# A graph layer and a two-of-eight expert layer on one core: the first routing chunk goes from 16 to 24 tiles, and six stages become four

## The chip, the cores and the metric

The kernel runs on one core of a Trainium2 chip. A core has TensorE (PE: matmuls and transposes into PSUM), VectorE (DVE), ScalarE (ACT), GpSimd (POOL) and SyncE (SP, which only issues transfers). Each engine works through its own list of instructions in order; they wait for each other through semaphores. The time is that of one launch on the device, in microseconds. The runs of the kernel before took 478.13 us in the median of three (477.9 to 480.83).

## The reference

The input x has 128 x 64 x 128 values, that is 8192 rows of 128.

```python
x = x + gnn(layernorm(x), adj, W1, b1, g1, be1, W2, b2, g2, be2)
x = x + ffn(layernorm(x), router_w, w1, w2, w3)

def gnn(f, A, ...):                      # batchnorm over all 8192 rows
    A_hat = normalised(A + eye)          # 64 x 64
    h = relu(batchnorm(einsum('nm,bmd->bnd', A_hat, f) @ W1.T + b1, g1, be1))   # 256 wide
    return batchnorm(h @ W2.T + b2, g2, be2)

def ffn(x, ...):                         # 8 experts, hidden width 341
    probs = softmax(x @ router_w.T)
    p, idx = top_k(probs, 2); p = p / sum(p)
    y_e = (silu(x @ w1_e.T) * (x @ w3_e.T)) @ w2_e.T
    return sum over the two chosen e of p_e * y_e
```

The kernel computes just the two experts that each row has chosen.

## The kernel before

A tile is 128 rows, so there are 64 tiles; a group is four tiles, so there are 16 groups. The graph layer runs first, up to about 98 us of the profiled execution. What follows has three parts.

**The loop over groups** (98 to 133 us). For group g TensorE transposes the graph layer's output back to rows (`back_to_rows`, L883), two groups ahead. The sum with x makes the new rows: VectorE does it from PSUM for some groups (`sums`, L624), and for groups `SUM0` to `SUM1 - 1` ScalarE copies the transposed block to a buffer of two places (`gx_out`, L426) and GpSimd adds it (L336). TensorE then transposes the new rows (`x_cols`, L892), ScalarE copies them (`xT_out`, L432), and TensorE multiplies by the router (`logits`, L900). VectorE takes the statistics of each tile (`row_stats`, L629).

**Routing** is done in chunks of tiles, `CHUNKS`. `route(c)` on VectorE picks the best two experts (eleven statements, L645 to L655, each waiting for the one before), finishes the rows' scale, waits for TensorE's `ranks(c)` (matmuls that count within a tile and over the tiles), runs two scans (L673) and gets each row's place in an expert's list (L677, semaphore `placed`). `route_end` makes places and gates ready (semaphore `routed`, L693). ScalarE does the roots and exponentials between. Its function tables are loaded by hand around each chunk (L443): in the loop behind group `G0 - 1` and `G0 + 2`, where `G0` is the number of groups in the first chunk. TensorE's `ranks(0)` stands in its loop behind group `G0 + 2`, and two short runs of matmuls whose result is not used (L932) in groups `G0` and `G0 + 3`. The scratch of the first chunk's selection, three arrays, is in PSUM (`sel0`), that of the second in SBUF (`selx`).

GpSimd then scatters each tile's rows (134 values) to `list1`, by expert, with an indirect DMA (L340).

**The expert slots.** The lists are read in slots of 128 rows of one expert. Pass 1 has `FIRST` = 71 slots and handles each row's first expert, pass 2 the next 71 its second. A slot is loaded by SyncE into one of 40 ring places (L265, L267), scaled by ScalarE in pass 1 (`z_rows`), transposed (L949), multiplied by w1 and w3 (`h13`, L963), gated (L479, L799), transposed (`hT`, L970), multiplied by w2 (`y`, L978), and added to the ring by VectorE (`y_add`, L805). GpSimd writes the ring place out: in pass 1 to `list2` by an indirect DMA (L347), in pass 2 to the output (L353). GpSimd's order is fixed: all its sums, all 64 tiles, the wait for the pads of list2 (`padded2`), 71 writes to list2, 71 writes to the output.

TensorE begins pass 1 when both chunks are placed. Between the passes it runs 18 matmuls whose result is not used (`warm(4, 18)`, L850), and pass 2's loads wait until the last 40 slots of pass 1 are written.

**Stages.** Pass 1 can start on full slots before all tiles are scattered. When `STAGE_ENDS[s]` tiles are in list1, `DUE[s]` slots are sure to be full: seven less than the tiles, and all 71 at the last stage. VectorE makes each stage's table (`table`, four steps, semaphore `tabled`): the first stage's in the loop over groups, the others between slots from slot `STAGE_AT[k]` on. SyncE walks through the stages: it waits for a table and for the tiles (`sent`), reads four list positions at a time (L239) and issues the loads. Ahead of the last stage it writes the pads, blank rows behind each expert's list in both lists (`pads`, L249).

## Time and profile before

| what | us |
|---|---|
| median of three runs | 478.13 (477.9 to 480.83) |
| profiled execution | 479.13 |
| its span | 477.3 |
| mean granted TensorE clock | 0.958 |
| busy: PE, DVE, ACT, POOL | 428.4, 295.4, 271.2, 269.9 |

The profile is one execution taken by the hardware profiler. Times in it are from the span's start. The granted clock is a share of 2.4 GHz, so 0.50 is 1.2 GHz. An engine's timeline merges like instructions that follow each other into one row; the bracket at its end gives the idle time before it and what ended it. The chain of waits follows the work that ended last back from the end.

### The profile page before, as it was taken

How to read it: one execution, taken by the hardware profiler on the slowest of the kernel's cores; microseconds unless marked ns; L12 is line 12 of the kernel's file. 1: busy time of each engine (PE TensorE's matmuls, PEld its weight loads, DVE VectorE, ACT ScalarE, POOL GpSimd, SP SyncE). 2: the span in 40 equal slices, each digit the busy share in tenths (PEclk: the TensorE clock that was granted, in tenths of full speed). 3: DMA queues.
4: the chain of work that ended last, by engine and by line, in shares of the span. 5: the costliest groups of instructions: out<-in, count | busy, mean ns of one | idle time of the engine just before them, and what ended most of it. 6: DMA issues, size and time to landing. Idle time of an engine off the chain costs nothing.

```text
span 477.3 us, 10220 instructions
## 1 busy us (share of the span) xinstructions
PE 428.4 (90%) x2907; PEld 383.7 (80%) x2907; DVE 295.4 (62%) x899; ACT 271.2 (57%) x655; POOL 269.9 (57%) x302
## 2 busy tenths in 40 slices
PE   0899989999914999999999999959999999999992
PEld 0666644489812999999999999849999999999992
DVE  5779648877599576776755555305555555555551
ACT  2588779269612567666666666205555555555551
POOL 3999753004770777772777777732444444454443
PEclk9999989999956799999999999989999999999997
DMA  7800242000012134366555322236773331010110
GB/s 208 250 9 1 83 125 74 0 2 0 30 53 63 47 83 111 95 159 122 160 155 155 129 90 94 89 100 187 200 200 104 102 91 37 24 35 31 33 34 12
DMA packets 38498, 42.74 MB, mean 90 GB/s; under 512 B 6896, under 2 KB 31519, under 8 KB 38449
## 3 DMA queue, kind: packets, MB, share of 16 engines
q1 hardware_dynamic: 30720, 24.92, 21.0%
q0 software_dynamic: 7728, 17.19, 10.5%
q8 instruction: 28, 0.46, 0.4%
q14 instruction: 22, 0.17, 0.1%
HBM read 23.08 MB, written 20.39 MB: 91 GB/s over the span
## 4 chain that ended last, share of the span: by engine, by line
PE 77%; DVE 9%; POOL 4%; ACT 3%; issue 3%; DMA 2%; SPq 0%; POOLq 0%; ACTq 0%; DVEq 0%
PE ps L963 27%; PE ps L978 18%; PE ps L970 9%; PE ps L845 6%; PE ps L866 5%; PE ps L949 4%; PE ps L837 3%; POOL list L347 2%; DVE st L629 2%; PE ps L872 1%; PE ps L850 1%; POOL arena L321 1%; DMA big<-list 1%; PE ps L900 1%; POOL rows L336 1%
## 5 line engine op out<-in xcount | busy, mean ns | idle before, releaser
L799 DVE TENSOR_TENSOR big<-ps,big 128x341 f32<-128x341 f32 x142 | 72.9, 513 | 104.5 <-ACT big L479 103.4
L963 PE MATMUL ps<-w13s,zTh 128*128 x568 | 127.2, 346 | 0.0
L479 ACT ACTIVATE big<-ps 128x341 f32<-128x341 f32 x142 | 64.5, 454 | 96.0 <-PE ps L963 95.3
L353 POOL DMA_INDIRECT out_rows<-big x71 | 69.7, 982 | 86.7 <-DVE big L805 79.1
L978 PE MATMUL ps<-w2s,hTs 114*128 (+1 forms) x852 | 118.5, 275 | 0.2
L978 PEld LDWEIGHTS ps<-w2s,hTs 114*128 114x128 f32 (+1 forms) x852 | 106.2, 191 | 0.6 <-issue 0.6
L963 PEld LDWEIGHTS ps<-w13s,zTh 128*128 128x128 f32 x568 | 90.5, 196 | 0.2
L347 POOL DMA_INDIRECT list<-big x71 | 70.0, 985 | 28.8 <-issue 18.9
L340 POOL DMA_INDIRECT list<-rows,place x64 | 61.5, 962 | 30.9 <-issue 18.8
L970 PE MATMUL ps<-ident,big 128*114 128x128 f32 x426 | 70.4, 274 | 0.2
L483 ACT ACTIVATE hTs<-ps 114x384 f32<-114x384 f32 x142 | 69.0, 486 | 2.0 <-PE ps L970 2.0
L963 PE MATMUL ps<-w13s,zTl 128*128 x284 | 68.9, 324 | 0.0
L475 ACT ACTIVATE zTh<-ps 128x128 fp32r<-128x128 f32 x142 | 39.3, 277 | 38.6 <-PE ps L949 38.6
L795 DVE TENSOR_TENSOR zTl<-ps,zTh 128x128 fp32r<-128x128 f32 x142 | 41.3, 291 | 27.3 <-ACT zTh L475 18.7
L970 PEld LDWEIGHTS ps<-ident,big 128*114 128x114 f32 x426 | 54.0, 136 | 4.0 <-DVE big L799 0.8
L805 DVE SCALAR_TENSOR_TENSOR big<-ps,big 128x128 f32<-128x128 f32 x142 | 49.8, 350 | 3.5 <-PE ps L978 3.3
L963 PEld LDWEIGHTS ps<-w13s,zTl 128*128 128x128 f32 x284 | 49.9, 192 | 0.0
L949 PE MATMUL ps<-ident,big 128*128 128x128 f32 x142 | 40.3, 284 | 10.3 <-DVE zTl L795 4.3
L321 POOL TENSOR_SCALAR arena<-rows,mean,rstd 128x128 f32<-128x128 f32 x48 | 37.3, 791 | 8.2 <-DVE rows L580 8.2
L470 ACT ACTIVATE big<-big 128x128 f32<-128x128 f32 x71 | 35.0, 494 | 2.5 <-DMA big<-list 2.5
L949 PEld LDWEIGHTS ps<-ident,big 128*128 128x128 f32 x142 | 20.6, 145 | 12.0 <-issue 7.0
L845 PE MATMUL ps<-aggT,gw1s 128*128 128x512 f32 x64 | 29.9, 593 | 0.0
(162 smaller groups left out, 481.4 us busy)
## 6 DMA issues: line engine op xcount, KB each, us to landing
big<-list SPq DMA_DIRECT2D x71, 131.0 KB, 2.3
big<-list SPq DMA_DIRECT2D x71, 67.0 KB, 2.1
st<-w_t SPq DMA_DIRECT2D x8, 341.0 KB, 6.2
list<-blank SPq DMA_DIRECT2D x9, 131.0 KB, 5.0
list<-big POOLq DMA_INDIRECT x71, 2.6
out_rows<-big POOLq DMA_INDIRECT x71, 2.3
list<-rows,place POOLq DMA_INDIRECT x64, 2.4
w2s<-w_t SPq DMA_DIRECT2D x8, 114.0 KB
```

The lines of the kernel that those rows point to most:

```text
L340: gp.indirect_dma_start(list1, bass.IndirectOffsetOnAxis(place1[:, t:t + 1], 0), rows[:, t, :], None).then_inc(sent[sum(t >= n for n in ST ...
L347: gp.indirect_dma_start(list2, bass.IndirectOffsetOnAxis(ring[:, i, PLACE:PLACE + 1].bitcast(i32), 0), ring[:, i, :], None, bounds_check=E ...
L353: gp.indirect_dma_start(out, bass.IndirectOffsetOnAxis(ring[:, i, HOME:HOME + 1].bitcast(i32), 0), ring[:, i, 0:C], None, bounds_check=TOK ...
L479: S.activation(sil[:, g % 2, :], ps13[g % 2][:, 0:HF], ACT.Silu).then_inc(silu_ok, 1)
L483: S.activation(hTs[:, g % 2, :], psh, ACT.Copy).then_inc(hT_ok, 1)
L799: V.tensor_tensor(hsl[:, g % 2, 0:HF], ps13[g % 2][:, HF:2 * HF], sil[:, g % 2, :], ALU.mult).then_inc(h_ok, 1)
L805: V.scalar_tensor_tensor(ring[:, i, 0:C], psy[g % 2], ring[:, i, gate:gate + 1], ring[:, i, 0:C], ALU.mult, ALU.add).then_inc(y_ev, 1)
L845: mm(psH[b][:, h, :], gw1s[:, h * P:(h + 1) * P], aggT[:, b, :], start=True, stop=True).then_inc(hid_mm, 1)
L949: nc.tensor.transpose(psz, ring[:, i, ROW1:ROW2], ident[:, :]).then_inc(zT_mm, 1)
L963: ins = mm(o, z[:, b, :], w13_at(e, part, c0, n), start=st, stop=sp_)
L970: ins = nc.tensor.transpose(psh[:, j * P:(j + 1) * P], hsl[:, g % 2, j * KC:(j + 1) * KC], ident[:, :])
L978: ins = mm(psy[g % 2], hTs[0:k, g % 2, j * P:(j + 1) * P], w2_at(e, j, k), start=(j == 0), stop=(j == 2))
```

## The change

The first chunk has 24 tiles and the second 40. There are four stages, which end at tiles 16, 28, 44 and 64, so `DUE` goes from 9, 13, 19, 27, 39, 71 to 9, 21, 37, 71. GpSimd sums ten groups (4 to 13) in place of eight. `G0` is 6 in place of 4; the first root and table load stand one group nearer to it, the exponentials, the unused matmuls one group further. The first chunk's selection keeps two scratch arrays in PSUM and takes the third from SBUF. The later tables are made from slots 2, 8 and 18.

```diff
--- before.py
+++ after.py
@@ -19,8 +19,8 @@
 
 
 
-CHUNKS = (16, 48)
-STAGE_ENDS = (16, 20, 26, 34, 46, 64)
+CHUNKS = (24, 40)
+STAGE_ENDS = (16, 28, 44, 64)
 STAGES = len(STAGE_ENDS)
 CAP = TOK + P
 CS = CAP // P
@@ -142,7 +142,7 @@
         psX = [ps[:, b, :] for b in (3, 4)]
         psL = [ps[:, b, :] for b in (5, 2)]
         n0 = E * CHUNKS[0]
-        sel0 = [ps[:, 5, (k + 1) * n0:(k + 2) * n0] for k in range(3)]
+        sel0 = [ps[:, 5, n0:2 * n0], ps[:, 5, 0:n0]]
         psR = [6 * 512, 7 * 512 - E * CHUNKS[1]]
         psC = [7 * 512, 512 - E * (CHUNKS[1] + 1)]
         ps13 = [flat[:, 1024 * b + PAD:1024 * b + PAD + 2 * HF] for b in (0, 1)]
@@ -188,7 +188,7 @@
             return (0, FIRST) if g < FIRST else (FIRST, NI)
 
 
-        SUM0, SUM1 = 4, 12
+        SUM0, SUM1 = 4, 14
 
         def on_pool(g):
             return SUM0 <= g < SUM1
@@ -453,10 +453,10 @@
                     gx_out(g + 2)
                 if g + AHEAD < GR:
                     bn_apply(g + AHEAD)
-                if g == G0 - 1:
+                if g == G0:
                     root(slice(0, CHUNKS[0]))
                     table_of(ACT.Exp, 0)
-                if g == G0 + 2:
+                if g == G0 + 3:
                     exps(0)
                     table_of(ACT.Sqrt, 1)
             root(slice(CHUNKS[0], T))
@@ -631,7 +631,7 @@
 
             def route(c):
                 t0, nt = chunk0[c], CHUNKS[c]
-                d, key, pf = sel0 if c == 0 else selx
+                d, key, pf = [*sel0, selx[2]] if c == 0 else selx
                 n, m = E * nt, E * (nt + 1)
                 tiles = slice(t0, t0 + nt)
                 te = lambda a: a[:, 0:n].rearrange("p (t e) -> p t e", e=E)
@@ -744,33 +744,40 @@
                 n0 = DUE[s - 1] if s else 0
                 table(step, n0, DUE[s] - n0, runs[0:1, 0, :, t], lane[:, 0, :], s == STAGES - 1)
 
+            counted_in = {}
+
+            def stage_table(step, s):
+
+                n0 = DUE[s - 1] if s else 0
+                c = int(STAGE_ENDS[s] > CHUNKS[0])
+                table(step, n0, DUE[s] - n0, counted_in[c][0:1, 0, :, STAGE_ENDS[s] - chunk0[c]], lane[:, 0, :],
+                      s == STAGES - 1)
+
             G0 = CHUNKS[0] // GT
             sums(0)
-            for g in range(1, G0):
+            for g in range(1, SUM0):
                 sums(g)
                 row_stats(g - 1)
-            row_stats(G0 - 1).then_inc(stat_ok, 1)
+            for g in range(SUM0 - 1, G0):
+                ins = row_stats(g)
+            ins.then_inc(stat_ok, 1)
             stats(1)
             ln_stats(slice(0, CHUNKS[0]))
             runs = route(0)
             route_end(0, 0)
             route_end(0, 1)
-            first = runs[0:1, 0, :, CHUNKS[0]]
-            late = range(SUM1, GR)
-            for k, g in enumerate(late):
+            counted_in[0] = runs
+            for k, g in enumerate(range(SUM1, GR)):
                 sums(g)
-                if k < 2:
-                    table(2 * k, 0, DUE[0], first, lane[:, 0, :], False)
-                    table(2 * k + 1, 0, DUE[0], first, lane[:, 0, :], False)
-                else:
-                    row_stats(G0 + 2 * k - 4)
-                    row_stats(G0 + 2 * k - 3)
-            for g in range(G0 + 4, GR):
+                stage_table(2 * k, 0)
+                stage_table(2 * k + 1, 0)
+            for g in range(G0, GR):
                 ins = row_stats(g)
             ins.then_inc(stat_ok, 1)
             stats(1)
             ln_stats(slice(CHUNKS[0], T))
             runs = route(1)
+            counted_in[1] = runs
             route_end(1, 0)
             route_end(1, 1)
             with nc.allow_low_precision(reason="places are whole numbers below 2**24"):
@@ -778,15 +785,13 @@
                               runs[0:1, :, :, CHUNKS[1]]).then_inc(counted, 1)
 
             STEPS = 4
-            STAGE_AT = (2, 6, 10, 16, 24)
+            STAGE_AT = (2, 8, 18)
 
             def between(g):
 
                 for k, g0 in enumerate(STAGE_AT):
                     if g0 <= g < g0 + STEPS:
-                        a, b = DUE[k], DUE[k + 1]
-                        table(g - g0, a, b - a, runs[0:1, 0, :, STAGE_ENDS[k + 1] - CHUNKS[0]], lane[:, 0, :],
-                              k + 1 == STAGES - 1)
+                        stage_table(g - g0, k + 1)
                 if 32 <= g < 32 + STEPS:
                     table(g - 32, FIRST, FIRST, runs[0:1, 1, :, CHUNKS[1]], lane[:, 6, :], True)
 
@@ -927,7 +932,7 @@
                     logits(g - 1)
                 if g + 2 < GR:
                     back_to_rows(g + 2)
-                if g in (G0, G0 + 3):
+                if g in (G0 + 1, G0 + 4):
                     for _ in range(5):
                         mm(ps[:, 2, 3 * P:], ident[:, :], ident[:, :], start=True, stop=True)
                 if g == G0 + 2:
```

GpSimd's list behind the graph layer, before:

```order
L336 TENSOR_TENSOR rows<-rows,st 128x4x128 [waits gx_ev,consts]
L336 TENSOR_TENSOR rows<-rows,st 128x4x128 [waits gx_ev] x7
L340 DMA list<-rows,place 66688x134 [waits routed]
L340 DMA list<-rows,place 66688x134 x15
L340 DMA list<-rows,place 66688x134 [waits routed]
L340 DMA list<-rows,place 66688x134 x47
L347 DMA list<-big 66688x262 [waits y_ev,padded2]
L347 DMA list<-big 66688x262 [waits y_ev] x70
L353 DMA out_rows<-big 8192x128 [waits y_ev] x71
```

and now:

```order
L336 TENSOR_TENSOR rows<-rows,st 128x4x128 [waits gx_ev,consts]
L336 TENSOR_TENSOR rows<-rows,st 128x4x128 [waits gx_ev] x9
L340 DMA list<-rows,place 66688x134 [waits routed]
L340 DMA list<-rows,place 66688x134 x23
L340 DMA list<-rows,place 66688x134 [waits routed]
L340 DMA list<-rows,place 66688x134 x39
L347 DMA list<-big 66688x262 [waits y_ev,padded2]
L347 DMA list<-big 66688x262 [waits y_ev] x70
L353 DMA out_rows<-big 8192x128 [waits y_ev] x71
```

Two sums (L336) and eight scatters (L340) have moved ahead of the wait for the second routing (the second row with `routed`); the writes to list2 and the output are the same in number.

VectorE's list at the end of the first stage's table (its third and fourth step are L724 to L738), before (L624 is a sum of a group, L629 a tile's statistics):

```order
L736 TENSOR_TENSOR arena<-arena 1x8 [waits dseq]
L738 MEMSET arena 1x1 [waits dseq]
L624 TENSOR_TENSOR rows<-ps,rows 128x4x128 [waits outT_mm]
L629 BN_STATS st<-rows 128x6 [waits x2_pool]
L629 BN_STATS st<-rows 128x6 x3
L629 BN_STATS st<-rows 128x6 [waits x2_pool]
L629 BN_STATS st<-rows 128x6 x3
L624 TENSOR_TENSOR rows<-ps,rows 128x4x128 [waits outT_mm]
L629 BN_STATS st<-rows 128x6 [waits x2_pool]
L629 BN_STATS st<-rows 128x6 x3
L629 BN_STATS st<-rows 128x6 [waits x2_pool]
```

and now:

```order
L624 TENSOR_TENSOR rows<-ps,rows 128x4x128 [waits outT_mm]
L724 TENSOR_TENSOR arena<-arena 1x8 [waits dseq]
L725 TENSOR_TENSOR arena<-arena 1x72
L726 TENSOR_REDUCE arena<-arena 1x9
L728 TENSOR_REDUCE arena<-arena 1x9 [waits dseq]
L729 SCALAR_TENSOR_TENSOR arena<-arena,num 1x9 [waits dseq]
L732 TENSOR_SCALAR etab<-arena 1x9 [waits dseq]
L733 TENSOR_SCALAR rtab<-arena 1x9
L736 TENSOR_TENSOR arena<-arena 1x8 [waits dseq]
L738 MEMSET arena 1x1 [waits dseq]
L629 BN_STATS st<-rows 128x6 [waits x2_pool]
L629 BN_STATS st<-rows 128x6 x3
```

Before, two more sums (L624) follow the table, and 48 statistics in all, eight of them between the two sums. Now the last of VectorE's sums stands ahead of the table's last two steps, and 40 statistics follow with no sum between them.

In SyncE's list the 16 pads (L249) stand, before and now, behind the loads of the last stage but one. Before, these loads were 12 and waited for tile 46; now they are 16 and wait for tile 44.

## Rows read from the trace of the kernel before

**Rows 1.** Page, part 1: busy time of each engine (share of the span), xinstructions.

```profile
PE 428.4 (90%) x2907; PEld 383.7 (80%) x2907; DVE 295.4 (62%) x899; ACT 271.2 (57%) x655; POOL 269.9 (57%) x302
```

**Rows 2.** Timeline of TensorE: start us, us, line, output<-input, xcount [idle before <-releaser].

```profile
156.03 1.48 PE L963 MATMUL ps<-w13s,zTh 128*128 x4
...
306.43 8.01 PE L850 MATMUL ps<-gw1s,ident 128*128 128x256 f32 x36 [0.49 <-issue]
318.60 0.45 PE L949 MATMUL ps<-ident,big 128*128 128x128 f32 x1 [4.16 <-DMA big<-list]
...
319.87 1.49 PE L963 MATMUL ps<-w13s,zTh 128*128 x4
...
326.51 0.87 PE L963 MATMUL ps<-w13s,zTh 128*128 x4
...
328.57 0.87 PE L963 MATMUL ps<-w13s,zTh 128*128 x4
```

**Rows 3.** Chain of waits over the change of passes: start us, us, what.

```profile
314.01 2.11 DMA list<-big
...
316.36 2.11 DMA big<-list
```

**Rows 4.** Windows over the change of passes: busy us by engine, then PEclk, DMA share, GB/s.

```profile
318.00:320.00 2.00, 0.70 (x3) 0.44 (x3) 0.29 (x1) 0.28 (x1) 0.00 (x0) 0.50 0.73 202
```

**Rows 5.** Timeline of GpSimd (POOL), the sums, scatters and list2 writes.

```profile
118.61 1.23 POOL L336 TENSOR_TENSOR rows<-rows,st 128x512 f32<-128x512 f32 x1 [2.28 <-ACT st L426]
...
122.55 1.19 POOL L336 TENSOR_TENSOR rows<-rows,st 128x512 f32<-128x512 f32 x1 [1.00 <-ACT st L426]
123.90 1.19 POOL L340 DMA_INDIRECT list<-rows,place  x1 [0.17 <-issue]
...
143.07 0.96 POOL L340 DMA_INDIRECT list<-rows,place  x1 [0.30 <-issue]
155.85 0.96 POOL L340 DMA_INDIRECT list<-rows,place  x1 [11.82 <-DVE rows L693]
...
215.23 0.96 POOL L340 DMA_INDIRECT list<-rows,place  x1 [0.30 <-issue]
223.71 1.00 POOL L347 DMA_INDIRECT list<-big  x1 [7.52 <-DMA list<-blank]
```

**Rows 6.** Timeline of SyncE's queue (SP), runs of DMA issues.

```profile
146.23 5.17 SPq L265 DMA_DIRECT2D big<-list  x9
...
208.65 9.23 SPq L249 DMA_DIRECT2D list<-blank  x16
```

**Rows 7.** Timeline of VectorE, first routing to first slot.

```profile
109.11 0.29 DVE L645 TENSOR_REDUCE sm<-ps 128x16 f32<-128x128 f32 x1 [1.14 <-PE ps L900]
...
113.32 1.07 DVE L533 SCALAR_TENSOR_TENSOR rows<-rt,rows 128x16 f32<-128x16 f32 x1
...
118.60 0.19 DVE L693 TENSOR_TENSOR rows<-sm,rows 128x16 f32<-128x16 f32 x1
...
126.37 0.15 DVE L724 TENSOR_TENSOR arena<-arena 1x8 f32<-1x8 f32 x1
...
127.86 0.06 DVE L738 MEMSET arena<- 1x1 f32 x1
...
130.59 7.80 DVE L629 BATCH_NORM_STATS2 st<-rows 128x6 f32<-128x128 f32 x40
...
139.57 0.55 DVE L645 TENSOR_REDUCE sm<-ps 128x48 f32<-128x384 f32 x1
...
146.95 0.24 DVE L533 SCALAR_TENSOR_TENSOR rows<-rt,rows 128x48 f32<-128x48 f32 x1
...
155.57 0.27 DVE L795 TENSOR_TENSOR zTl<-ps,zTh 128x128 fp32r<-128x128 f32 x1
```

**Rows 8.** Timeline of TensorE, two turns of the loop over groups.

```profile
127.28 0.60 PE L892 MATMUL ps<-ident,rows 128*128 128x128 f32 x4
...
129.00 0.60 PE L892 MATMUL ps<-ident,rows 128*128 128x128 f32 x4
```

## The prediction

> **What bounds the kernel now.** I read the page first: TensorE is busy for 428 of 477.3 us [rows 1], so a gain must come from a hole in its work or from its clock. Then TensorE's timeline from the first expert slot on [rows 2]. The two passes of 71 slots go at 2.06 us a slot (326.51 to 328.57), and between them lies the largest hole behind the start: the 18 fillers end at 306.43 + 8.01 = 314.44, and the first slot of pass 2 starts its expert matmuls only at 319.87. The chain of waits there [rows 3] says why: the write of pass 1's last slot into list2 leaves GpSimd at 314.01 and lands 2.11 later, and the load of pass 2's first slot takes another 2.11 (316.36 to 318.47). GpSimd issued that last write about 7.5 us after TensorE had finished the slot. The window from 318 to 320 there [rows 4] shows a granted clock of 0.50, so TensorE restarts at 1.2 GHz.
>
> Why GpSimd is late stands in its own timeline [rows 5]. It scatters 16 tiles from 123.90 to 144.0, idles 11.8 us for the second routing, scatters 48 tiles from 155.85 to 216.2, and idles 7.5 us until the pads of list2 have landed. From 223.71 on it writes 71 slots without a rest, (314.01 - 223.71) / 70 = 1.29 us each. It never catches up with TensorE, which is why it, and not TensorE, ends pass 1. SyncE's timeline [rows 6] has the cause of the 7.5 us: the pads are issued from 208.65 to 217.88, behind the loads of the last stage but one, and POOL starts 5.8 us behind the last issue.
>
> The start of pass 1 is VectorE's [rows 7]: 40 row statistics to 138.4, the second routing, and the first slot's remainder at 155.57, 0.46 ahead of the first expert matmul (156.03).
>
> **Part by part.** Edits that cost nothing by themselves: the same 64 tiles, 142 slots and loads are processed, and all that vanishes is two stage tables, 16 small VectorE instructions each, that lay beside the slots.
>
> *GpSimd's sums.* Its last two sums start 1.97 us apart on average ((122.55 - 118.61) / 2 [rows 5]). Two more groups: the last starts at 122.55 + 2 x 1.97 = 126.5 and ends at 127.7, so the scatter starts at about 127.8 in place of 123.90. The first routing must be done by then. It waits for the sixth group's logits rather than the fourth's. In the old run the first statement starts at 109.11; two loop turns of 1.7 to 2.0 us later is 112.8 (ScalarE's table load, that stood between the fourth and fifth group, moves behind the seventh). The old routing takes 9.7 us (109.1 to 118.8); at 24 tiles I take 11.3, so it ends at 124.1. Slack 3.7 us. Bounds of the start: 126.5 (the pace of 1.3 us that the sums could have) and 130 (each at 3 us, as with a table load between them); I take 127.8, the pace of the nearest rows.
>
> *The first stage.* It still needs 16 tiles. Tile 16 is issued 19.2 us behind the first (123.90 to 143.07), SyncE's first load starts 3.2 us behind that (146.23 [rows 6]) and takes some 2.3: 127.8 + 19.2 + 3.2 + 2.3 = 152.5. ScalarE's scaling, the transpose and the copy add 1.3: 153.8.
>
> *The second routing.* TensorE's loop turns in 1.72 us (127.28 to 129.00 [rows 8]). Group 13's sum ends at 127.7, so the transposes of group 15 are ready at about 129.5 and VectorE sums it until 130.2. Steps 2 and 3 of the first stage's table now stand behind this sum; they take 1.5 us (126.37 to 127.9 [rows 7]). Then the same 40 statistics, which now start at 131.7 in place of 130.59: + 1.1 us. The routing of 40 tiles is shorter: eleven selection statements go from 0.55 us at 384 columns towards 0.29 at 128, so at 320 each saves 0.065, in sum 0.7. The other 10.7 us of that stretch save 13% (one sixth would be in proportion, and each has a fixed part), 1.4. Together 2.1 us less to the end. Bounds: 0.7 (the selection alone) and 2.9 (all 17.2 us from 138.4 to 155.57 in proportion to 40/48). So the routing ends at 155.57 + 1.1 - 2.1 = 154.6, behind the 153.8 of the first slot's data: the first slot moves from 156.03 to about 155.2. I take - 0.7 us, from - 1.5 to + 1.5.
>
> *GpSimd's queue.* 24 tiles at 1.263 us from 127.8 end at 158.1, past the end of routing 2: the 11.8 us of idling are gone. 40 more end at 208.6 in place of 216.2.
>
> *SyncE's queue and the pads.* These now follow stage 2 (tile 44, slot 36). Tile 44 goes out at 182.1 and has landed by 185.2; its 16 loads at 0.6 us (5.17 / 9 and a table read per four [rows 6]) last until about 197; reads and 16 pad issues (9.2 us) end at about 207, and the first write to list2 starts 5.8 us later, S = 213 in place of 223.7. What hides this: the last write must be issued by 314.4 - 0.7 - 4.6 = 309.1 (4.6 us separate the last issue from the landed load with its transpose start [rows 3]), so S may be as late as 309.1 - 70 x 1.29 = 218.8. Slack 5.8 us. With S = 213 GpSimd catches up at about slot 64 and the end of pass 1 is TensorE's.
>
> *The stages.* Slot g starts at about 156 + 0.5 + 2.06 g. Stage 1 (slots 9 to 20, tile 28) is ready at 165, ahead of its table, which is made in slots 2 to 5 as before; what TensorE loses there (pass 1 ends 0.8 us later than 70 full slots would have it) stays. Stage 2 from slot 21: loads land from 189, wanted by ScalarE two slots ahead, 196. Stage 3 from slot 37: tile 64 landed at 211.7, loads by 216, wanted at 228. Slack 7 and 12 us.
>
> *The change of passes.* The chain would now allow a transpose at 306.4 - 0.7 + 1.0 + 2.1 + 0.2 + 2.1 = 311.1, but the fillers hold TensorE until 313.7. They are what is late next. The first transpose comes at 313.8. Without the 0.7 us of the start that is 314.5 against 318.60: 4.1 us won. Slots at full clock: from the first expert matmul to that of the fourth slot it took 6.64 us (319.87 to 326.51); without the half clock it is 1.06 for a slot without the work of the one before, 1.45 with the transposes of hidden values, and 2.05 for the first whole one: 4.56 in all, an estimate from the slot's 2.06 us. Won: 2.1 us; and 0.2 in the first transpose and copy. No hole larger than about a microsecond remains to lower the clock: the 4.16 us before the first transpose stand in its row.
>
> **A rule against the change.** In the row of the reciprocal root's last statement [rows 7] 128 x 16 elements took 1.07 us; the same statement on 128 x 48 takes 0.24. A GpSimd sum ran beside the long one and none beside the short one. Two more sums and a longer first routing give more such meetings: three of them, 0.85 us each, are 2.5 us, which the 3.7 us of slack in front of the scatter still hold. Only one that falls into the selection holds up TensorE's rank matmuls and with them the loop. The Trainium skill, "SBUF — State Buffer", section "SBUF: two separate sides", says that the port pair which VectorE and GpSimd share is locked for a whole instruction and that the loser waits, among others when a VectorE operation has two SBUF inputs. By that rule the selection's fourth mask, which now reads scratch in SBUF rather than PSUM, is exposed as well, and the sum would come to 471.9 instead of 471.0. The trace agrees, as the 1.07 us shows.
>
> **Sum.** - 0.7 (start) - 4.1 - 2.3 (change of passes) = - 7.1 us. The profiled execution took 479.13 (span 477.3): 472.0. The median of the runs is 1.0 below it, 478.13, so I forecast **471.0**.
>
> **Rivals.**
> 1. *Late first stage* (chance 0.15). The meetings above, or slower sums, put the scatter's start at 130 to 132. Each meeting costs up to 0.85 us; if it hits the selection, TensorE stands in its rank matmuls and the whole loop moves. The first slot then waits for tile 16 rather than for VectorE: start + 1.5 to + 3.5, total 473 to 475. For: the margin is 0.8 us. Against: 3.7 us of slack in the first routing.
> 2. *The clock falls anyway* (0.06). Single transposes and a wait of a microsecond behind the fillers let it drop; 2.1 us stay lost: 473.1. Against: it fell only in the long hole [rows 4].
> 3. *GpSimd still ends pass 1* (0.08). Pads or their landing come more than 5.8 us later than I have them. Each microsecond beyond costs one; at + 8 the hole is back in part and with it the clock: 474 to 477, at the worst 478.
> 4. *Slower* (0.04). Fewer, larger stages: slots 21 to 36 now wait for tile 44 and not tile 34. If its rows land after 192.5, TensorE stands. That happens if the scatter's pitch grows from 1.26 to over 1.43 us a tile ((192.5 - 127.8 - 3.1) / 43); the gain is eaten at 1.60, and 1.71 gives 471.0 + 12.1 = 483. Against: with one exception of 0.2 us every scatter of the old trace keeps 1.26.
>
> Forecast 0.67. One per cent (4.8 us) is about what can be told from no change. **Chances**: faster by over 1% (under 473.35) 0.67 and 0.1 from the rivals, less a little for what I have not seen: 0.76; same 0.19; slower 0.05. **Range**: 468.8 (start - 1.5, and the 0.8 us stall of slot 9 gone) to 475.5 (rival 1, most of rival 3).
>
> **What would show it.** GpSimd's first scatter at about 128, no idling at 158, list2 writes from about 213; SyncE's pads from about 198; VectorE's first remainder at 154.6 and the first expert matmul within 1.5 us of 155.2; in the change of passes fillers followed at once by the transpose, with the granted clock at 1.00; pass 2 as before. It is wrong if the first slot starts after 158, if a hole stays behind the fillers, or if slots 21 or 37 stand.

## The result, and the profile after

The changed kernel takes **475.19 us** in the median of 19 runs; the kernel before took 479.46 beside it on the same chip. The ratio is 0.9917 with an interval of 0.9891 to 0.9944: 4.0 us won (means of 474.66 and 478.63), where 7.1 were forecast. Five slower executions of the kernel before, at 482.66 to 485.51 us, are left out of this ratio, as such ones are of every ratio below, while the medians hold all; without them its median is 478.24, so the base is the 478.13 I started from and the shortfall lies in the change. The 19 runs lie in two groups, nine from 472.3 to 473.44 and ten from 475.19 to 477.94; the profiled execution, 476.41 with a span of 474.6, is of the second group. That matters below: a second profile of the same kernel (x0_after, in the experiments) is of the first.

I cut the span of the profiled execution at the first expert matmuls of the two passes.

| stretch | before | after | moved | forecast |
|---|---|---|---|---|
| start to pass 1's first expert matmul | 156.03 | 158.87 | + 2.84 | - 0.7 |
| from there to pass 2's first | 163.84 | 159.57 | - 4.27 | - 4.1, and 0.2 of the 2.3 |
| from there to the end | 157.43 | 156.16 | - 1.27 | - 2.1 |

So the hole closed as forecast, and the start went the other way. In the other profile, x0_after, the three stretches moved by + 0.40, - 5.21 and - 1.29. The middle one has two parts: pass 1 itself went from 150.40 to 150.66 us (149.72 in x0_after), and from the start of the fillers to the first expert matmul it went from 13.44 to 8.91. TensorE's timeline at the change of passes (start, us, engine, line, operation, count, idle time before and what ended it), which answers to [rows 2]:

```profile
309.53 8.01 PE L855 MATMUL ps<-gw1s,ident 128*128 128x256 f32 x36 [0.44 <-issue]
317.38 0.27 PE L954 MATMUL ps<-ident,big 128*128 128x128 f32 x1
...
318.44 0.89 PE L968 MATMUL ps<-w13s,zTh 128*128 x4
...
319.51 0.87 PE L968 MATMUL ps<-w13s,zTh 128*128 x4
...
321.14 0.87 PE L968 MATMUL ps<-w13s,zTh 128*128 x4
...
322.76 0.51 PE L975 MATMUL ps<-ident,big 128*114 128x128 f32 x3 [0.44 <-issue]
...
323.81 0.87 PE L968 MATMUL ps<-w13s,zTh 128*128 x4
```

The transpose follows the fillers without a gap, and the first four expert matmuls take 0.89 us, which is full speed. The window that held a granted clock of 0.50 before [rows 4] now shows 1.00 (columns as there; the clock is the third number from the right):

```profile
318.00:320.00 2.00, 1.66 (x11) 1.66 (x12) 0.58 (x2) 0.60 (x2) 0.00 (x0) 1.00 0.57 146
```

GpSimd's and SyncE's timelines around the pads, against [rows 5] and [rows 6]:

```profile
219.44 1.00 POOL L347 DMA_INDIRECT list<-big  x1 [5.66 <-DMA list<-blank]
```
```profile
154.68 49.60 SPq L265 DMA_DIRECT2D big<-list  x37
205.04 9.19 SPq L249 DMA_DIRECT2D list<-blank  x16
```

The pads go out at 205.04, 3.6 us sooner than before (208.65) and not the 10.6 I had. Behind its last tile (212.83) GpSimd still idles 5.66 us for them, and its first write to list2 moves from 223.71 to 219.44. That was enough.

Now the start. TensorE's timeline in the loop over groups:

```profile
115.42 1.28 PE L937 MATMUL ps<-ident 128*128 128x128 f32 x10
...
118.27 0.63 PE L888 MATMUL ps<-ident,big 128*128 128x128 f32 x4
...
121.17 1.09 PE L888 MATMUL ps<-ident,big 128*128 128x128 f32 x4
...
125.36 2.21 PE L937 MATMUL ps<-ident 128*128 128x128 f32 x10
```

The same four transposes (L888) take 0.63 us at 118.27 and 1.09 at 121.17; the same ten unused matmuls take 1.28 and 2.21. From about 121 to 127 TensorE ran at half clock, and the windows say it directly:

```profile
118.00:120.00 2.00, 2.00 (x16) 1.58 (x16) 1.86 (x7) 2.00 (x4) 1.43 (x2) 1.00 0.00 0
120.00:122.00 2.00, 2.00 (x14) 2.00 (x13) 1.97 (x6) 0.82 (x2) 0.84 (x1) 0.62 0.00 0
122.00:124.00 2.00, 2.00 (x12) 2.00 (x11) 1.93 (x3) 1.68 (x5) 1.02 (x1) 0.50 0.04 8
124.00:126.00 2.00, 2.00 (x10) 2.00 (x11) 1.86 (x7) 1.99 (x4) 0.17 (x1) 0.50 0.00 0
126.00:128.00 2.00, 2.00 (x15) 2.00 (x14) 0.46 (x2) 1.14 (x2) 1.19 (x1) 0.68 0.00 0
```

TensorE was busy for the whole of each 2 us, the last ahead of the fall too, yet the clock went down. In the profile of before it is 1.00 through all of this loop. What it did to the sums and the scatter shows on GpSimd:

```profile
122.97 1.19 POOL L336 TENSOR_TENSOR rows<-rows,st 128x512 f32<-128x512 f32 x1 [2.13 <-ACT st L426]
126.51 1.19 POOL L336 TENSOR_TENSOR rows<-rows,st 128x512 f32<-128x512 f32 x1 [2.34 <-ACT st L426]
130.00 1.19 POOL L336 TENSOR_TENSOR rows<-rows,st 128x512 f32<-128x512 f32 x1 [2.31 <-ACT st L426]
131.36 1.20 POOL L340 DMA_INDIRECT list<-rows,place  x1 [0.17 <-issue]
```

The last two sums stand 3.5 us apart, not 1.97 as in [rows 5], and the scatter starts at 131.36 in place of 127.8. VectorE waits for the same transposes:

```profile
131.05 0.69 DVE L624 TENSOR_TENSOR rows<-ps,rows 128x512 f32<-128x512 f32 x1 [4.55 <-PE ps L888]
...
135.51 7.60 DVE L629 BATCH_NORM_STATS2 st<-rows 128x6 f32<-128x128 f32 x39
```

Its statistics start at 135.3 in place of 131.7, and the second routing and the first slot follow from there.

### The profile page after: what moved, and what is told of

It is laid out like the page before. It is cut to its first block, busy times and chain, and to the rows that moved or that the text cites. A ratio compares the mean times of both kernels' runs of the same rounds, so it can differ in the third digit from the quotient of the medians.

```text
span 474.6 us, 10190 instructions
## 1 busy us (share of the span) xinstructions
PE 430.3 (91%) x2907; PEld 385.6 (81%) x2907; DVE 294.9 (62%) x865; ACT 272.6 (57%) x657; POOL 274.4 (58%) x304
## 3 DMA queue, kind: packets, MB, share of 16 engines
q0 software_dynamic: 7728, 17.19, 10.6%
## 4 chain that ended last, share of the span: by engine, by line
PE 83%; DVE 8%; ACT 2%; POOL 2%; issue 1%; DMA 1%; SPq 0%; POOLq 0%; ACTq 0%; DVEq 0%
PE ps L968 28%; PE ps L983 19%; PE ps L975 10%; PE ps L850 6%; PE ps L871 5%; PE ps L954 3%; PE ps L842 3%; PE ps L855 3%; PE ps L905 2%; DVE st L629 2%; PE ps L888 1%; PE ps L877 1%; PE ps L897 1%; POOL arena L321 1%; POOL rows L336 1%
## 5 line engine op out<-in xcount | busy, mean ns | idle before, releaser
L340 POOL DMA_INDIRECT list<-rows,place x64 | 63.2, 988 | 19.4 <-issue 19.4
L336 POOL TENSOR_TENSOR rows<-rows,st 128x512 f32<-128x512 f32 x10 | 11.9, 1191 | 38.9 <-ACT st L426 38.9
```

The costliest lines, as they stand in the source:

```text
L340: gp.indirect_dma_start(list1, bass.IndirectOffsetOnAxis(place1[:, t:t + 1], 0), rows[:, t, :], None).then_inc(sent[sum(t >= n for n in ST ...
```

## The experiments

Theory A of the expectations is that the clock in the loop over groups took the missing time, because the unused matmuls moved; C is that the pads' new place alone closes the hole. What else an expectation weighs is told in it. Each ratio is to the kernel before in runs on the same chip (its median there: 478.42 for the first four runs, 478.96 for the next four, 479.51 for the last three).

### x0_after: the changed kernel once more

No edit.

> The changed kernel again, for a second profile. Theory A (TensorE's clock falls in the loop over groups between about 120 and 127 us, and this is most of what the start lost): executions differ by whether it falls. If this profile shows it at 1.00 all the way from 98 to 136 us, the scatter begins near 128 and the first expert matmul near 155.5; if it falls again, near 131.4 and 158.9. Theory B (two more GpSimd sums and the port meetings delay the loop by themselves): the scatter begins at 131 whatever the clock does. Ratio to before 0.992 under both.

Measured: 473.4 us, ratio 0.99 (0.9854 to 0.9945). The profiled execution took 473.01, span 471.2, with a granted clock of 1.00 in the loop up to 132 us (0.87 from 132 to 134, where its last matmuls stand). GpSimd's timeline in it:

```profile
121.97 1.20 POOL L336 TENSOR_TENSOR rows<-rows,st 128x512 f32<-128x512 f32 x1 [1.33 <-ACT st L426]
125.50 1.18 POOL L336 TENSOR_TENSOR rows<-rows,st 128x512 f32<-128x512 f32 x1 [2.34 <-ACT st L426]
127.26 1.18 POOL L336 TENSOR_TENSOR rows<-rows,st 128x512 f32<-128x512 f32 x1 [0.58 <-ACT st L426]
128.61 1.19 POOL L340 DMA_INDIRECT list<-rows,place  x1 [0.17 <-issue]
```

The first expert matmul comes at 156.43, 2.44 sooner than in the other profile of the same kernel. Here, too, the first of the last two sums comes 3.5 us behind the one before it, with the clock up. So two things are separate: the clock (2.4 us, in one of these two executions) and a start of + 0.4 rather than - 0.7 that comes without any fall of it.

### x1_fills: a third run of unused matmuls in the loop

```diff
-                if g in (G0 + 1, G0 + 4):
+                if g in (G0, G0 + 2, G0 + 4):
```

> Changed kernel with three runs of unused matmuls in the loop (groups 6, 8 and 10) in place of two (7 and 10). Theory A: the clock stays at 1.00, the scatter begins at 127.5 to 129 although one more run of 1.1 us stands in the loop, and the first expert matmul comes at about 156; ratio to the changed kernel 0.994 (3 us less). Theory B: one more run only adds, 1 us later than the changed kernel.

Measured: 474.76, ratio 0.9931 (0.9899 to 0.9962). The clock was 1.00 through the loop in its profile, but the first scatter came at 130.02 and the first expert matmul at 157.83: against x0_after the third run costs 1.4 us, about its own 1.3. The gain that A promised did not come in the median. Whether the fall became rarer, 12 runs don't say.

### x4_before_gap: the kernel before, its unused matmuls further apart

```diff
-                if g in (G0, G0 + 3):
+                if g in (G0, G0 + 5):
```

> Kernel before, with the second run of unused matmuls moved from group 7 to group 9, two turns later. Theory A: the stretch without it lets the granted clock fall to 0.50 between 115 and 121 us in the profile, and the loop ends 2 to 4 us later; ratio 1.004 to 1.008. Theory B: the loop keeps its pace, ratio 1.000.

Measured: 481.04, ratio 1.007 (1.0047 to 1.0094). TensorE's windows:

```profile
116.00:118.00 2.00, 1.24 (x8) 1.25 (x9) 1.30 (x7) 1.99 (x6) 0.74 (x1) 0.82 0.00 0
118.00:120.00 2.00, 2.00 (x11) 2.00 (x12) 0.00 (x0) 1.21 (x3) 0.66 (x2) 0.50 0.00 0
```

The clock fell in a stretch of the loop in which the kernel before keeps 1.00, and the first expert matmul comes at 158.19 in place of 156.03. Over 12 runs, moving one run by two groups costs 0.7%, with a window in the profile where the clock went; that speaks for A as a mechanism of this loop. (Here TensorE shows 1.24 us of work in the 2 us in which the clock fell, unlike in the profile after.) It doesn't show that the new placing lets the clock fall in the changed kernel: x0_after has the same placing and kept it, and x3_pads, next, has the old placing and lost it.

### x3_pads: the kernel before, pads ahead of its fourth stage

```diff
-                if s == STAGES - 1:
+                if s == 3:
                     pads()
```

> Kernel before, with one edit: the pads are issued ahead of the loads of the fourth stage rather than the last. No routing change. GpSimd's writes to list2 then begin at about 216.5 in place of 223.7 and end 7.2 us earlier, so pass 2's first transpose follows the fillers at 314.5 (4.1 us won) and the clock does not fall there (1.3 us won, as the changed kernel showed). Both theories on the change of passes: 5.4 us less, ratio 0.989. If instead the number of scatters behind the second routing is what counts, only 0 to 2 us.

Measured: 479.91, ratio 1.0007 (0.9977 to 1.0037). SyncE's timeline:

```profile
189.17 9.07 SPq L249 DMA_DIRECT2D list<-blank  x16
200.03 60.03 SPq L265 DMA_DIRECT2D big<-list  x48
```

In its profile the hole between the passes is closed: fillers at 317.60, the next expert matmul at 326.51, 8.91 behind, as after the change. But this profile doesn't show that the pads closed it. It is one of the slowest executions of this kernel (484.39), with the clock at 0.50 in the loop from about 123 on and the first expert matmul at 162.66, so TensorE itself reached the end of pass 1 11 us later, while the writes to list2 start where they did before (223.71):

```profile
223.15 1.17 POOL L347 DMA_INDIRECT list<-big  x1 [0.30 <-issue]
```

The loads of that stage now stand behind 9 us of pads, and TensorE loses some 3 us within pass 1 (21.24 busy of 24 between 200 and 224). That the gain of one place was given back at the other is the reading that fits a ratio of 1.0007; this run doesn't separate the two. Its loop is that of the kernel before, so the old kernel knows the fall of the clock as well.

### y1_pads1: the kernel before, pads ahead of its second stage

```diff
-                if s == STAGES - 1:
+                if s == 1:
                     pads()
```

> Kernel before, with the pads issued ahead of the second stage's loads, where SyncE stands idle. The run with the pads ahead of the fourth stage closed the hole between the passes but opened one of about 3.3 us within pass 1, since the loads of that stage then came 8 us late. Theory C (GpSimd's end of pass 1 was set by its start at 223.7, and the pads' 7.5 us alone are enough to close the hole): writes to list2 begin at 216.5, no hole within pass 1, first transpose of pass 2 right behind the fillers; 4.1 + 1.3 = 5.4 us less, ratio 0.989. Theory D (only the eight scatters that moved ahead of the second routing do it): ratio 1.000.

Measured: 474.04, ratio 0.9908 (0.9872 to 0.9944). SyncE, GpSimd and TensorE in its profile:

```profile
157.03 9.36 SPq L249 DMA_DIRECT2D list<-blank  x16
170.00 69.07 SPq L265 DMA_DIRECT2D big<-list  x46
```
```profile
216.75 1.00 POOL L347 DMA_INDIRECT list<-big  x1 [0.30 <-issue]
```
```profile
306.03 8.01 PE L850 MATMUL ps<-gw1s,ident 128*128 128x256 f32 x36 [0.54 <-issue]
...
314.94 0.89 PE L963 MATMUL ps<-w13s,zTh 128*128 x4
```

There the pads fall into a pause in which SyncE waits anyway, for the second stage's tiles and for its table, which VectorE ends at 168.87 (168.48 in the kernel before). GpSimd goes from its last tile to list2 without idling, and the hole is gone. One line gives the ratio of the whole change: C holds, and here the start is not late, so nothing but the pads can have closed the hole. With the old chunks and sums the first expert matmul is at 156.24, and 158.70 us lie between the passes' first ones, against 158.63 in x0_after.

### x2_sum8: the changed kernel with eight sums on GpSimd

```diff
-        SUM0, SUM1 = 4, 14
+        SUM0, SUM1 = 4, 12
```

A second edit in this run makes the first stage's table behind the first two of VectorE's four sums, so its last two steps no longer stand behind the last sum.

> Changed kernel with GpSimd summing eight groups (4 to 11) as before and VectorE groups 12 to 15. Theory B (GpSimd's two more sums delay the start): the scatter begins with the routing of 24 tiles, at 126 to 127 in place of 128.6 with the clock up; VectorE is held longer by its own sums, and the second routing ends within 0.5 us of where it did; first expert matmul within 0.5 us of 156.4, ratio to before 0.990. If the port meetings matter for the start, 1 us less. Theory A: the clock decides, and it may fall in this one as well.

Measured: 469.79, ratio 0.9858 (0.9806 to 0.991). VectorE and GpSimd:

```profile
125.62 0.21 DVE L693 TENSOR_TENSOR rows<-sm,rows 128x24 f32<-128x24 f32 x1
125.74 0.68 DVE L624 TENSOR_TENSOR rows<-ps,rows 128x512 f32<-128x512 f32 x1
...
127.40 0.67 DVE L624 TENSOR_TENSOR rows<-ps,rows 128x512 f32<-128x512 f32 x1
...
130.35 0.69 DVE L624 TENSOR_TENSOR rows<-ps,rows 128x512 f32<-128x512 f32 x1 [0.23 <-PE ps L889]
```
```profile
126.12 1.19 POOL L340 DMA_INDIRECT list<-rows,place  x1 [2.63 <-DVE rows L693]
```

And VectorE in x0_after at the same place:

```profile
125.29 0.20 DVE L693 TENSOR_TENSOR rows<-sm,rows 128x24 f32<-128x24 f32 x1
128.72 0.69 DVE L624 TENSOR_TENSOR rows<-ps,rows 128x512 f32<-128x512 f32 x1 [3.22 <-PE ps L888]
...
130.76 0.67 DVE L624 TENSOR_TENSOR rows<-ps,rows 128x512 f32<-128x512 f32 x1
...
132.87 0.29 DVE L629 BATCH_NORM_STATS2 st<-rows 128x6 f32<-128x128 f32 x1
```

and in the kernel before:

```profile
123.59 0.69 DVE L624 TENSOR_TENSOR rows<-ps,rows 128x512 f32<-128x512 f32 x1 [4.80 <-PE ps L883]
```

With ten sums on GpSimd VectorE idles 3.22 us behind the first routing, with nothing to do until group 14. (The kernel before has such a pause too, 4.80 us, but the sums of groups 12 and 13 come behind it, and the table between them.) With eight it goes straight on: group 12, the first half of the table, group 13, the second half, then groups 14 and 15. Its statistics start at 130.96 rather than 132.87. Only 0.4 us of that comes from the last sum, 130.35 rather than 130.76. The other 1.5 us are the table's last two steps, which in x0_after stand between the last sum and the statistics (131.36 to 132.87) and here are over at 129.5. The first expert matmul comes at 154.51, 1.9 us before that of x0_after, and the first scatter at 126.12 rather than 128.61. My expectation, within 0.5 us of 156.4, priced the two sums too low: with the place of the table that came with them they cost the start about 2 us. No run moves the sums and leaves the table where it is.

### x6_six: the changed kernel with six stages

```diff
-STAGE_ENDS = (16, 28, 44, 64)
+STAGE_ENDS = (16, 20, 28, 36, 46, 64)
...
-            STAGE_AT = (2, 8, 18)
+            STAGE_AT = (2, 6, 10, 16, 24)
```

> Changed kernel with six stages (tiles 16, 20, 28, 36, 46, 64) and their tables at slots 2, 6, 10, 16 and 24. The number of stages costs nothing either way: no slot waits for a stage but the tenth, in both. Same time as the changed kernel within 1 us, ratio to before 0.990. A rival: with four stages TensorE stands for a stage within pass 1, then six would be 1 us faster.

Measured: 473.09, ratio 0.9893 (0.9853 to 0.9933), which can't be told from the changed kernel. First expert matmul at 155.92, first write to list2 at 219.69. Four stages in place of six neither win nor cost time that these runs resolve. What they gave is margin: with six the pads, behind the loads of tile 46, go out at 206.89 (202.06 in x0_after), the writes to list2 start 3.9 us later than the 215.80 of x0_after, and pass 2's first load lands 0.33 us behind the fillers, where in x0_after it is not waited for.

### x5_short: the changed kernel with ten fillers in place of 18

```diff
-                    warm(4, 18)
+                    warm(4, 10)
```

> Changed kernel with 10 unused matmuls between the passes in place of 18. If these are what is late next there: they end 3.6 us sooner, the first load of pass 2 lands some 5.5 us behind the end of pass 1's last slot, and the first transpose comes about 2 us sooner; ratio to the changed kernel 0.996. A rival: the hole of 1 to 2 us behind them lowers the clock, which costs 1.3 us again, so 0 to 1 us less.

Measured: 470.64, ratio 0.9862 (0.9816 to 0.9909). TensorE at the change of passes:

```profile
308.85 4.55 PE L855 MATMUL ps<-gw1s,ident 128*128 128x256 f32 x20 [0.40 <-issue]
314.49 0.30 PE L954 MATMUL ps<-ident,big 128*128 128x128 f32 x1 [1.09 <-DMA big<-list]
```

From pass 1's first expert matmul to the first transpose of pass 2 it is 155.68 us (158.81 to 314.49) against 158.51 (158.87 to 317.38) in the profile after. The fillers were indeed what was late next, and the load is next behind them, 1.09 us later.

The clock fell in the loop of this profile too, earlier than in the profile after and with TensorE busy throughout:

```profile
116.00:120.00 4.00, 4.00 (x24) 4.00 (x23) 3.31 (x10) 2.45 (x6) 1.18 (x1) 0.56 0.00 0
```

The window of 4 us before it, from 112 on, shows 0.58. The loop is that of the changed kernel, and the first expert matmul, 158.81, is as late as in the profile after. The execution, 473.43, is of the slower two of its six (the others took 469.43 to 470.92).

### z1_sum8_short, z2_pads_short and z3_spread: the pieces together

z1_sum8_short is x2_sum8 with `warm(4, 10)`. z2_pads_short is y1_pads1 with `warm(4, 10)`. z3_spread is z1_sum8_short with the unused matmuls of the loop spread out:

```diff
-                if g in (G0 + 1, G0 + 4):
-                    for _ in range(5):
+                if 5 <= g <= 11:
+                    for _ in range(2):
                         mm(ps[:, 2, 3 * P:], ident[:, :], ident[:, :], start=True, stop=True)
```

> Changed kernel with GpSimd summing eight groups and 10 unused matmuls between the passes: the two edits that each gained, together. If they add: 2.2 us at the start and 1.5 to 2 us at the change of passes, ratio to before 0.980 to 0.983, 469 us or less. If the start's gain brings the list2 writes onto the path of the shorter change of passes, only one of them counts: 0.986.

> Kernel before with the pads ahead of the second stage and 10 unused matmuls between the passes; no change to chunks, sums or the number of stages. GpSimd's last list2 write is issued at about 307, one write behind the last slot, so the shorter run is worth 1 us at most, since the chain write, landing, load ends at 311.6 against fillers at 310.5: 2 to 3 us less than with 18, ratio to before 0.985. If GpSimd, which without the eight scatters moved forward is never idle, is the bound: 0.989.

> As the kernel with eight sums and 10 unused matmuls between the passes, with the loop's ten unused matmuls in two runs replaced by two in each of the turns 5 to 11. Theory A: spread out they hold the clock at 1.00 in every execution, the slower third of the executions (mean clock under 0.96) is gone, mean over all executions 1 us lower; where the clock stayed up anyway, within 0.5 us of the same. If the clock falls for another reason than the stretch without dense matmuls, the share of slower executions stays.

| kernel | median, us | ratio | interval |
|---|---|---|---|
| z1_sum8_short | 470.27 | 0.9808 | 0.9769 to 0.9846 |
| z2_pads_short | 472.31 | 0.9849 | 0.9821 to 0.9876 |
| z3_spread | 470.67 | 0.9824 | 0.9785 to 0.9864 |

z1_sum8_short has the best ratio of the study, 1.9% under the kernel before, where the change has 0.8%; x5_short and x2_sum8 have medians as low as its own, so that the two edits add up is not shown. Two edits of one line each to the old kernel (z2) give 1.5%. In the profile of z1 the shorter fillers show their price; these are the first three slots of pass 2 and one window there:

```profile
314.27 0.89 PE L969 MATMUL ps<-w13s,zTh 128*128 x4
...
315.35 1.28 PE L969 MATMUL ps<-w13s,zTh 128*128 x4
...
317.70 1.47 PE L969 MATMUL ps<-w13s,zTh 128*128 x4
```
```profile
316.00:318.00 2.00, 2.00 (x10) 1.93 (x9) 0.99 (x3) 0.72 (x3) 0.00 (x0) 0.50 0.52 152
```

The profiles of z2_pads_short and z3_spread show the same fall to 0.50 behind the ten fillers (316 to 318 and 314 to 316), and only that of x5_short kept 1.00. From the first slot's expert matmuls to the third slot's it took 2.71 us in x5_short, 3.43 in z1, 3.64 in z2 and 4.01 in z3, so in three of four profiles 0.7 to 1.3 us of the shorter fillers' gain went back, as the rival in the expectation of x5_short had it. z3_spread had 1.00 through the loop in its profile, and its runs don't differ from those of z1: three of its six still show a mean clock of 0.961 or less, against two of six. Whether spreading the matmuls makes the fall in the loop rarer stays open.

## Why the prediction was wrong at the start, and how the rest came out

**What failed: the terms of the start**, "*GpSimd's sums*" and "*The second routing*", which gave - 0.7 us with bounds of - 1.5 and + 1.5. Measured: + 2.84 in the profile after, + 0.40 in x0_after. Three things, of which I had the first two too small and the third not at all.

- *The pace of the added sums.* I took 1.97 us for each from [rows 5]. It was 3.53 and 1.76 with the clock up (121.97, 125.50, 127.26), 3.54 and 3.49 with it down. The mean of the neighbouring rows hid that ScalarE's copies come unevenly, once its exponentials and a table load stand between them. The last sum ended at 128.44 instead of 127.7 and the scatter started at 128.61 instead of 127.8 even in the good case.
- *Where the two sums came from.* I costed them as GpSimd's work and took + 1.1 us for VectorE's statistics, which were to start at 131.7, with the table's last 1.5 us already behind the last sum. In x0_after they start at 132.87, and that is the whole difference between - 0.7 and + 0.40: from there to the first expert matmul it took 23.56 us, where I had 23.5. What I did not cost is that VectorE loses work it would have done in idle time: it stood 3.22 us behind the first routing (4.55 in the profile after). x2_sum8 gives the price of the two sums and the table's place together: 1.9 us at the first expert matmul, 1.5 of them the table's. Its first expert matmul, 154.51, is 1.5 before that of the old kernel, the lower bound I had: that is what the longer first chunk and the shorter second routing give. The two sums and the table ate it and 0.4 more.
- *TensorE's clock in the loop.* The change moves the unused matmuls by one group (and the loop turns they stand between), and I listed that among the moved things and put no price on it. My rival 2, that the clock falls anyway, stood only at the change of passes. The two profiles of the changed kernel differ by 2.44 us at the first expert matmul and by 0.94 from there to the fillers (slot 3 of pass 1 still ran its matmuls in 1.49 us at 163.35, against 0.88 at 160.85), together 3.4, the difference of the spans (474.6, 471.2). The slower ten of the 19 runs lie 3.5 us above the faster nine in the mean, and among the changed kernel and its variants the profiles with the fall are of executions in the slower group of their kernel (after, x5_short, z1_sum8_short), those of x0_after and x2_sum8 without it in the faster. So the fall in the loop is the reading that fits; it is not shown for the executions without a profile. Of the four profiles with the changed kernel's loop (after, x0_after, x5_short, x6_six) two have it. Whether the change makes it more frequent is open: x4_before_gap speaks for it, x1_fills, z3_spread and the fall in x3_pads don't. What failed in the forecast is that a loop whose clock can fall was given one value.

Rival 2 also said of the clock that it fell only in the long hole of [rows 4]. That was misread: the first slot of pass 1 in [rows 2] ran its matmuls in 1.48 us as well, behind another stretch in which TensorE hardly worked. Inside the loop the old profile has no fall.

Of the rivals, the first (late first stage) named the outcome of the profile after, a first slot 1.5 to 3.5 us later and 473 to 475 (+ 2.84, and 475.19 in the median), but neither the mechanism nor the + 0.40 of x0_after. Its meetings on the port did happen. Five VectorE statements met a GpSimd sum, two of which are:

```profile
112.46 1.17 DVE L560 TENSOR_TENSOR rv<-rt,rv 128x24 f32<-128x24 f32 x1
...
123.15 1.43 DVE L696 TENSOR_TENSOR arena<-arena 128x384 f32<-128x384 f32 x1
```

The statement at L560 takes 0.20 us on 128 x 40 elements in the second routing, with no sum beside it. The Trainium skill, "SBUF — State Buffer", section "SBUF: two separate sides", has a VectorE operation with two SBUF inputs wait for the shared port pair while GpSimd holds it; the trace agrees, with 0.97 us lost there. But none of the five fell into the selection, which ran undisturbed from 113.55 to 117.84, and the routing's end (126.5) was still ahead of GpSimd's last sum (130.00). The 3.7 us of slack carried them, as argued. That the one statement of the selection which now has both inputs in SBUF (L652, at 116.29) met no sum is luck of the moment: GpSimd's sums there ran from 114.57 to 115.76 and from 117.85 on.

**What was mis-sized: the clock at the change of passes.** I priced its return at 2.1 us, with 4.56 from the first expert matmul to the fourth slot. It took 5.37 (318.44 to 323.81), so 1.27 was won. The second slot runs 1.07 behind the first, as estimated; the third 1.63 behind the second, where I had 1.45, and the fourth 2.67 behind the third, where I had 2.05. Of these last 0.62, 0.44 are a gap ahead of the transposes of hidden values (322.76) that the sum did not have.

**What held.** GpSimd no longer ends pass 1; the fillers are late next, at 8.01 us, and the transpose follows them at once; cutting them (x5_short) shows the load 1.09 us behind. - 4.1 and - 0.2 were forecast for the middle stretch and - 4.27 measured. That the two agree so well is partly luck: the hole alone gave - 4.53, and pass 1 gave 0.26 back, the slow third slot (0.94 against x0_after) less 0.68 from the stall of slot 9, which shrank although I had let it stay. No other slot stands for its stage. The idling at 158 is gone: GpSimd goes from tile to tile.

**What held with a miss inside it: the pads.** I had them at 198 and list2 at 213. They came at 205.04 and 219.44 (202.06 and 215.80 in x0_after). The 16 loads ahead of them took what I had given them with their table reads, 12.0 us against 11.8; they started 7.1 us late, at 192.26 and not 185.2. 3.6 of these are the scatter's start. Another 1.7 are its pace: tile 44 was issued at 187.35, and between 145 and 157 several tiles stood 1.4 to 1.67 us apart in place of 1.26. The last 1.8 lie between the issue of tile 44 and the first load, 4.9 us where I took 3.1. S could be as late as 218.8, and 3.5 more with the start 3.5 later; 219.44 left 2.9 us of the 5.8. With half the margin nothing would have been left. x6_six shows the edge: by the same sum its S could be 219.5 (first expert matmul 0.7 behind 155.2), it was 219.69, and the first load was waited for.

**Which part of the change did it.** The gain is that of an earlier first write to list2, and it is the pads that set it: y1_pads1 gets the same gain with their place alone, and in the profile after GpSimd waited for them, too. By the spans of one profile each, the larger first chunk adds 1.9 us (469.1 in x2_sum8, 471.0 in y1_pads1), and moving two sums to GpSimd takes this away again (471.2 in x0_after).

## What to carry to other kernels

A wait at the very end of a pass can have its cause 100 us earlier, in the place of a few fixed transfers within an issuing queue; before re-cutting stages, try to put those transfers into a pause of that queue. When work moves from an engine to another, cost it on both: an engine that had idle time just there gives up work for nothing, what stood among that work may land behind it on the path (here half a table, 1.5 us), and the path through two engines may deliver later than the one it replaces. Whatever keeps a clock up is load-bearing: a run of unused matmuls that moves by a group needs a price and a rival of its own, and one profile of a kernel shows only one of the clock's courses.

## What the runs showed of the hardware

TensorE's granted clock went from 1.00 (2.4 GHz) to 0.50 (1.2 GHz) at about 121 us of the loop over groups while the profile shows the engine busy for all of the 2 us before, with transposes of 128 x 128 and matmuls of 8 columns. The same kernel did it in one profiled execution and not in the other, and x5_short, with the same loop, did it at about 112, again with TensorE shown busy throughout. In the profile after it came back at about 127, behind ten unused 128 x 128 matmuls, and cost 2.4 us at the first expert matmul. In z1_sum8_short the fall (0.57 between 120 and 128) and the first expert matmul at 157.25 belong together in the same way, against 154.51 in x2_sum8, where the loop is the same: 2.7 us. Behind ten fillers and a wait of 1.06 to 1.35 us for the first load of pass 2 the clock fell to 0.50 in three profiles of four; behind 18 fillers and a wait of at most 0.33 us it stayed at 1.00 in all six profiles of after, x0_after, x1_fills, x2_sum8, x6_six and y1_pads1.
